# Expert gate of an audio tower: gate weights stationary in 32 columns instead of the tokens, logits turned by one transpose

**Trace summary.** The page is one execution under the profiler, slowest core; times in us unless marked ns, Lnnn a source line. Parts: engine busy times, 40 slices in busy tenths (PEclk is TensorE's granted clock), DMA queues, the critical chain, the costliest instruction groups (busy, mean ns, idle before and its releaser), DMA issues.

```text
span 1555.5 us, 39837 instructions
## 1 busy us (share of the span) xinstructions
PE 1525.1 (98%) x11469; PEld 1285.3 (83%) x11470; DVE 1007.5 (65%) x2934; ACT 929.8 (60%) x2131; POOL 867.1 (56%) x1079
## 2 busy tenths in 40 slices
PE   6999999999999999999999999999999999999997
PEld 3788888888888888888888888887778799999997
DVE  4567777677767677777677767678420147777775
ACT  4666666666666666666666666665433345555553
POOL 4555666665666665666665666662120026666665
PEclk9999999999999999999999999999999999999999
DMA  3001000011000011000011000001374323333332
GB/s 128 11 21 36 26 26 27 25 38 35 25 25 27 25 38 35 25 25 27 25 38 35 25 25 27 27 29 49 111 215 136 107 59 47 47 48 48 48 46 28
DMA packets 88129, 71.59 MB, mean 46 GB/s; under 512 B 10112, under 2 KB 79744, under 8 KB 87936
## 3 DMA queue, kind: packets, MB, share of 16 engines
q1 hardware_dynamic: 69616, 57.48, 12.9%
q0 software_dynamic: 17872, 13.01, 5.8%
q10 hardware_dynamic: 576, 0.27, 0.1%
HBM read 39.28 MB, written 32.10 MB: 46 GB/s over the span
## 4 chain that ended last, share of the span: by engine, by line
PE 96%; DVE 2%; ACT 1%; issue 0%; DMA 0%; POOL 0%; POOLq 0%; SPq 0%; ACTq 0%; DVEq 0%
PE side_ps L1059 16%; PE score_ps L1120 15%; PE side_ps L1089 7%; PE bank L1307 6%; PE score_ps L1307 6%; PE bank L1211 5%; PE bank L1140 5%; PE bank L1059 5%; PE side_ps L1090 3%; PE bank L1158 3%; PE bank L1319 3%; PE side_ps L1319 3%; PE score_ps L1195 3%; PE side_ps L1195 3%; PE bank L1162 3%; PE bank L1141 2%
## 5 line engine op out<-in xcount | busy, mean ns | idle before, releaser
L526 POOL TENSOR_TENSOR sq<-xl 128x374 f32<-128x374 f32 x240 | 194.1, 809 | 208.3 <-ACT xl L637 207.7
L1120 PE MATMUL score_ps<-xnT,wide 128*128 128x187 f32 x1512 | 305.3, 324 | 0.0
L895 DVE TENSOR_REDUCE neg_max<-score_ps 128x2 f32<-128x374 f32 x378 | 205.1, 543 | 144.7 <-PE score_ps L1120 135.3
L1120 PEld LDWEIGHTS score_ps<-xnT,wide 128*128 128x128 f32 x1512 | 244.3, 188 | 38.8 <-issue 0.6
L808 DVE COPY wide<-side_ps 128x374 f32<-128x374 f32 x253 | 138.3, 547 | 122.7 <-PE side_ps L1090 116.7
L637 ACT ACTIVATE xl<-side_ps,b_in_sb 128x374 f32<-128x374 f32 x248 | 142.0, 573 | 106.1 <-PE side_ps L1059 103.0
L574 POOL TENSOR_TENSOR z_sum<-z_sum,z 128x374 f32<-128x374 f32 x192 | 186.1, 993 | 14.7 <-ACT z L637 14.4
L609 POOL DMA_INDIRECT out_rows<-h_raw,tile_ids x76 | 118.8, 1563 | 78.4 <-DVE h_raw L1027 65.2
L672 ACT ACTIVATE wide<-score_ps,neg_max 128x187 f32<-128x187 f32 x378 | 136.2, 414 | 43.2 <-DVE neg_max L895 43.1
L1059 PE MATMUL side_ps<-xl,w_in_sb 128*128 128x374 f32 x372 | 154.8, 498 | 0.2
L1089 PE MATMUL side_ps<-xnT,q_sb 128*128 128x256 f32 x506 | 151.5, 381 | 1.5 <-DVE wide L808 0.9
(11 more groups left out here) (180 smaller groups left out, 3405.4 us busy)
## 6 DMA issues: line engine op xcount, KB each, us to landing
xin<-in_xT SPq DMA_DIRECT2D x31, 374.0 KB, 3.1
z<-sorted_rows SPq DMA_DIRECT2D x101, 66.0 KB, 1.8
xn2T_store<-xn2T SPq DMA_DIRECT2D x32, 187.0 KB, 2.9
sq<-xn2T_store SPq DMA_DIRECT2D x31, 192.0 KB, 2.4
h_store<-rows SPq DMA_DIRECT2D x32, 128.0 KB
wide<-in_w SPq DMA_DIRECT2D x16, 256.0 KB, 3.8
w_sb<-in_w SPq DMA_DIRECT2D x1, 2048.0 KB, 9.3
h_store<-rows SPq DMA_DIRECT2D x32, 59.0 KB
```

Source lines behind the costliest of these rows:

```text
L526: gp.tensor_tensor(sq[i][:, h, :], xl[i][:, h, :], xl[i][:, h, :], ALU.mult).then_inc(s["squared"], 1)
L895: dve.tensor_reduce(neg_max[0:score_rows(n), n % 4, :], scores_in(c, n), AX.X, ALU.max, negate=True)\
L1120: v = pe.matmul(out[:, t, :], q, xnT[p][:, half * HALF:half * HALF + TOK], start=True, stop=True)
```

**Old kernel.**

| | before |
|---|---|
| time, median of 3 | 1557.29 us (1557.13 to 1559.21) |
| the profiled execution: its own time | 1557.31 us |
| its span in the profile | 1555.5 us |
| granted TensorE clock, mean | 0.997 |
| TensorE matmul busy | 1525.1 us (98%) |
| TensorE weight loads busy | 1285.3 us (83%) |
| VectorE busy | 1007.5 us (65%) |
| ScalarE busy | 929.8 us (60%) |
| GpSimd busy | 867.1 us (56%) |
| the chain that ended last | PE 96%, DVE 2%, ACT 1% |

**Reference program.**

```python
h = _L0_tok_ref(x, ...)                      # token mixer, stride 2: 64 x 187 tokens of 128
h = h + _L0_attn_ref(_layernorm(h), Q, V)    # 8 heads
h = h + _L0_ffn_ref(_layernorm(h), ...)      # the gate is in here

def _L0_ffn_ref(x, gate_w, w1, w2, w3, sw1, sw2):
    xf = x.reshape(-1, D)
    logits = xf @ gate_w.T                   # D = 128, E = 8 experts
    wts, idx = jax.lax.top_k(logits, K)      # K = 1
    wts = jax.nn.softmax(wts, axis=-1)
    comb = jnp.einsum('nke,nk->ne', jax.nn.one_hot(idx, E, dtype=xf.dtype), wts)
    h = jax.nn.silu(jnp.einsum('nd,eid->nei', xf, w1)) * jnp.einsum('nd,eid->nei', xf, w3)
    y = jnp.einsum('nei,edi->nd', h * comb[:, :, None], w2)
    y = y + jax.nn.gelu(xf @ sw1.T, approximate=False) @ sw2.T
    return y.reshape(x.shape)
```

**Patch.** The gate's operands are exchanged. The 8 gate columns are padded with zeros to 32 and are the stationary operand; each of the three tiles of xn2T moves past them (128 columns) and gives 32 rows of a turned result, in free columns 374 to 501 of pv_ps, ahead of the weighted sums in step 3. VectorE copies the 96 x 128 block to SBUF, one transpose turns it into d_ps, and maximum and index read it there. The copy of the 24 logits to SBUF is gone. Routing moves from step 2 to 5, rank from 4 to 6, places from 5 to 7, second merge and second norm from 7 to 8, its variance from 8 to 9, its scaling from 9 to 10, its transposes from 10 to 11, their copy from step 11 to step 0 of the next iteration, the heads' second transposes from 6 to 7, and the scatters from 7 and 10 to 8 and 11.

```diff
--- before.py
+++ after.py
@@ -224,7 +224,8 @@
         ve2 = sb("ve2", [128, RT])
         rstd2 = sb("rstd2", [128, RT])
         xn2T = sb("xn2T", [128, PADDED])
-        logits = sb("logits", [128, RT, E])
+        gate_pad = sb("gate_pad", [128, 32])
+        lgT = sb("lgT", [32 * RT, 128])
         top = sb("top", [128, RT, 8])
         top_i = sb("top_i", [128, RT, 8], U32)
         top_f = sb("top_f", [128, RT])
@@ -346,7 +347,7 @@
             "qx_mm", "qx_ok", "xv_mm", "xv_ok", "h_kept",
             "score_mm", "max_ok", "exp_ok", "pT_tr", "pTA_ok", "pTB_ok", "pv_mm", "oT_ok", "oT_tr",
             "rden_ok", "attn_ok", "h2_ok", "stat2", "mean2", "var2_eps", "rstd2_ok", "xn2_ok",
-            "xn2_tr", "xn2T_ok", "gate_mm", "logits_ok", "top_ok", "topi_ok", "topf_ok",
+            "xn2_tr", "xn2T_ok", "gate_ready", "gate_mm", "lgT_ok", "lg_tr", "top_ok", "topi_ok", "topf_ok",
             "istop_ok", "chosen_ok", "rank_mm", "place_ok", "placeof_ok", "placef_ok", "placei_ok",
             "next_ok", "ids_stepped", "ids_ok", "pad_ok", "padded",
             "table_step", "table_ok",
@@ -552,7 +553,7 @@
                         for h in range(2):
                             gp.tensor_tensor(x_sq[:, h, :], xin[:, h, :], xin[:, h, :], ALU.mult)\
                               .then_inc(s["x_squared"], 1)
-                    if n == 8 and runs(d):
+                    if n == 9 and runs(d):
                         wait_apart(gp, s["mean2"], d * RT + RT, s["filled"])
                         gp.tensor_scalar(ve2[:, :], mv2[:, :, 1], EPS, None, ALU.add).then_inc(s["var2_eps"], 1)
                         wait(gp, s["var2_eps"], d + 1)
@@ -573,7 +574,7 @@
                             right = z[0] if k == 2 else z[i + 1]
                             gp.tensor_tensor(z_sum[:, h, :], left[:, h, :], right[:, h, :], ALU.add)\
                               .then_inc(s["z_added"], 1)
-                    if n == 7 and runs(e):
+                    if n == 8 and runs(e):
 
                         wait_apart(gp, scattered[par], (e - par) * (RT * 8), s["filled"])
                         wait_apart(gp, s["ids_stepped"], e, s["filled"])
@@ -583,7 +584,7 @@
                         wait_apart(gp, s["xn2_ok"], e * RT + RT, s["filled"])
                         wait_apart(gp, s["placei_ok"], e + 1, s["filled"])
                         scatter_rows(0, par)
-                    if n == 10 and runs(e):
+                    if n == 11 and runs(e):
                         for t in range(1, RT):
                             scatter_rows(t, par)
 
@@ -747,6 +748,7 @@
                 dve.memset(xv[p][:, :, :, HD:HD + 1], 1.0)
                 dve.memset(xv[p][:, :, :, HD + 1:VW], 0.0)
                 dve.memset(xv_tail[p][:, :, :, :], 0.0)
+            dve.memset(gate_pad[:, :], 0.0)
             dve.memset(rden[:, :], 0.0).then_inc(s["dve_const"], 1)
             dve.wait_ge(s["core_ready"], 1)
             dve.wait_ge(s["core_loaded"], 32)
@@ -816,12 +818,12 @@
 
             def choose(e):
 
-                wait_apart(dve, s["logits_ok"], e + 1, s["gp_const"])
+                wait_apart(dve, s["lg_tr"], e + 1, s["gp_const"])
                 for t in range(RT):
-                    dve.max(top[:, t, :], logits[:, t, :]).then_inc(s["top_ok"], 1)
+                    dve.max(top[:, t, :], d_ps[:, 32 * t:32 * t + E]).then_inc(s["top_ok"], 1)
                 wait_apart(dve, s["top_ok"], e * RT + RT, s["gp_const"])
                 for t in range(RT):
-                    dve.max_index(top_i[:, t, :], top[:, t, :], logits[:, t, :]).then_inc(s["topi_ok"], 1)
+                    dve.max_index(top_i[:, t, :], top[:, t, :], d_ps[:, 32 * t:32 * t + E]).then_inc(s["topi_ok"], 1)
                 wait(dve, s["topi_ok"], e * RT + RT)
                 dve.tensor_copy(top_f[:, :], top_i[:, :, 0]).then_inc(s["topf_ok"], 1)
                 wait(dve, s["topf_ok"], e + 1)
@@ -894,10 +896,10 @@
                         wait(dve, s["score_mm"], c * STEPS + n + 1)
                         dve.tensor_reduce(neg_max[0:score_rows(n), n % 4, :], scores_in(c, n), AX.X, ALU.max, negate=True)\
                            .then_inc(s["max_ok"], 1)
-                    if n == 1 and runs(e):
-                        wait(dve, s["gate_mm"], e + 1)
-                        dve.tensor_copy(logits[:, :, :], d_ps[:, 0:RT * E].rearrange("p (t e) -> p t e", t=RT))\
-                           .then_inc(s["logits_ok"], 1)
+                    if n == 0 and runs(e):
+                        wait(dve, s["xn2_tr"], e + 1)
+                        wait(dve, s["xn2T_stored"], e * 16)
+                        dve.tensor_copy(xn2T[:, :], d_ps[:, 0:PADDED]).then_inc(s["xn2T_ok"], 1)
                     if n == 0 and runs(c):
                         qx_copy(c, 7, par)
                     if n == 1 and runs(b):
@@ -905,8 +907,6 @@
                         pool(b, 1)
                     if n == 1 and runs(c):
                         values_copy(c, par)
-                    if n == 2 and runs(e):
-                        choose(e)
                     if n == 3 and runs(b):
                         wait(dve, s["h_out"], b + 1)
                         layernorm([h_raw[:, t, :] for t in range(RT)], st1, mv1, "stat1", "mean1", b)
@@ -916,36 +916,40 @@
 
                         wait(dve, s["pv_mm"], d * 2 + 2)
                         weighted_copy(1)
+                    if n == 4 and runs(e):
+                        wait(dve, s["gate_mm"], e + 1)
+                        dve.tensor_copy(lgT[:, :], pv_ps[0:32 * RT, COLS:COLS + 128]).then_inc(s["lgT_ok"], 1)
                     if n == 4 and runs(b):
                         wait(dve, s["rstd1_ok"], b + 1)
                         for t in range(RT):
                             dve.tensor_scalar(xn[:, t, :], h_raw[:, t, :], mv1[:, t, 0:1], rstd1[:, t:t + 1],
                                               ALU.subtract, ALU.mult).then_inc(s["xn_ok"], 1)
                     if n == 5 and runs(e):
+                        choose(e)
+                    if n == 7 and runs(e):
                         place_rows(e, par)
                     if n >= 6 and runs(b):
                         qx_copy(b, n - 6 + (n > 9), 1 - par)
-                    if n == 7 and runs(d):
+                    if n == 8 and runs(d):
                         merge(d, 1, 1 - par)
-                    if n == 7 and runs(d):
+                    if n == 8 and runs(d):
                         wait(dve, s["h2_ok"], d * 2 + 2)
                         layernorm([h2[1 - par][:, t, :] for t in range(RT)], st2, mv2, "stat2", "mean2", d)
-                    if n == 9 and runs(d):
+                    if n == 9 and runs(b):
+                        qx_copy(b, 4, 1 - par)
+                    if n == 10 and runs(c):
+
+                        wait(dve, s["pv_mm"], c * 2 + 1)
+                        weighted_copy(0)
+                    if n == 10 and runs(d):
                         wait(dve, s["rstd2_ok"], d + 1)
                         wait(dve, scattered[1 - par], (d - 1 + par) * (RT * 8))
                         for t in range(RT):
                             dve.tensor_scalar(rows[1 - par][:, t, 0:D], h2[1 - par][:, t, :], mv2[:, t, 0:1],
                                               rstd2[:, t:t + 1], ALU.subtract, ALU.mult).then_inc(s["xn2_ok"], 1)
-                    if n == 9 and runs(b):
-                        qx_copy(b, 4, 1 - par)
-                    if n == 10 and runs(c):
-
-                        wait(dve, s["pv_mm"], c * 2 + 1)
-                        weighted_copy(0)
-                    if n == 11 and runs(d):
-                        wait(dve, s["xn2_tr"], d + 1)
-                        wait(dve, s["xn2T_stored"], d * 16)
-                        dve.tensor_copy(xn2T[:, :], d_ps[:, 0:PADDED]).then_inc(s["xn2T_ok"], 1)
+                    if isinstance(it, int) and (it, n) == (0, 11):
+                        dve.wait_ge(s["attn_weights"], 48)
+                        dve.tensor_copy(gate_pad[:, 0:E], gate_sb[:, :]).then_inc(s["gate_ready"], 1)
 
             iterations(dve, step)
 
@@ -1043,6 +1047,8 @@
                 wait(pe, s["mix_act"], mix_free(a, u))
                 if u % 4 == 3 and not (isinstance(a, int) and a < 2):
                     wait(pe, s["oT_ok"], {3: a * 2 - 5, 7: a * 2 - 4, 11: a * 2 - 4, 15: a * 2 - 3}[u])
+                    if u == 7:
+                        wait(pe, s["lgT_ok"], a - 3)
                 if outer:
                     if isinstance(a, int) and a == 0 and u == 2:
                         pe.wait_ge(s["core_ready"], 2)
@@ -1140,6 +1146,27 @@
                     pe.transpose(dst[:, h, 0:128], keys_of(p[:, h, :]), ident[:, :])
                 pe.transpose(dst[:, :, 128:HALF], keys_of(p[0:TAILS, 2, :]), ident[0:TAILS, 0:TAILS])\
                   .then_inc(s["pT_tr"], 1)
+
+            def gate(e, a):
+
+                wait(pe, s["gate_ready"], 1)
```

(42 more changed lines are left out.)

**Estimate beforehand.** TensorE, busy 600.00 of 600 us, was taken to set the pace. Per pair 0.59 - 0.28 - 0.12 = 0.19 us saved, over 32 pairs 6 us in all, giving 1551.5 us, range 1547.5 to 1556.5.

**Outcome.** Run time went up by 2.2%.

The changed kernel takes 1591.49 us (median of 4 runs, 1590.09 to 1592.65) against 1557.55 us for the kernel before (its median of 4 runs): ratio 1.0216, 95% interval 1.0199 to 1.0232. It is 34 us slower.

What follows compares the result with a forecast made beforehand.

Steps and rivals of the forecast that it cites:

- the old gate: Removed from TensorE's stream: six gate records, three products in two passes each, costing 0.59 us a pair.
- the new one: Gate products beside the weighted sums: six records in three overlapping column groups, 0.22 to 0.35 us; logits' transpose 0.11 to 0.15.
- the column groups might not overlap: Strongest opposing case: six gate passes make 0.64 us, 0.75 with transpose against 0.59; kernel about 1562 us; slower given 0.1.
- beside the weighted sums the entry is paid already: New gate products stand next to the weighted sums, whose entry from full width already costs about 0.1 us.
- Rank, norm and head transposes only move: TensorE's rank, norm and head transposes change place only; no cost was given for them in the sum.
- one new link: Routing, logits' transpose to rank: VectorE needs about 1.5 us, TensorE has some 2.5 us of work between; no wait expected.
- VectorE has 432 us of work: Steady stretch of 600 us, TensorE busy throughout; the small copy and reading logits from PSUM fall in VectorE's slack.

**Why the prediction was wrong.**

The forecast was 1551.5 us, 6 us faster, with 1547.5 to 1556.5 as the range; measured were 1591.5.

**The main cause.** The change moves work of VectorE and GpSimd by a step, so that two groups of VectorE instructions come to run beside rows of GpSimd instructions that read SBUF, and VectorE is held there longer than before. Both groups stand just ahead of work that TensorE needs. The first is the scaling of the second norm, three instructions beside GpSimd's additions. Before, one of the three took over 0.8 us; now two take 1.01 each, and the group takes 2.43 us instead of 1.42. The second is VectorE's two pooling additions beside GpSimd's squares. In every second iteration the first of them takes 2.46 us instead of 0.58, and the group 2.72 us instead of 1.46.

With the squares made to wait for the pooling additions, nothing left out, the kernel took 1576.7 us in place of 1591.5. With GpSimd's additions of two steps cut to 8 columns as well (their sums are then incomplete), it took 1559.3. So 32 us of the loss of 34 go with the two collisions. Cutting the additions alone gave 4 us only (one run), since the pooling collision then came in every steady iteration. The cut also takes work off GpSimd, which is less clean than a wait. That the scaling was held, and not merely late, is seen in the length of its instructions, 1012 ns in the middle with the additions and 343 without, as each begins only after its waits are met.

The Trainium skill, SBUF — State Buffer, section "Who interferes with whom", says that VectorE and GpSimd share one pair of SBUF ports, that a VectorE copy or tensor_scalar in a two-port mode, or any VectorE instruction with two SBUF inputs against a GpSimd read, takes it exclusively, and that the later one blocks fully. The traces agree: scaling (one SBUF tensor) and pooling (two) both stretched, while score maxima and copies out of PSUM kept 0.53 to 0.55 us beside the same GpSimd work. It says also that whichever issues first has the pair for its whole instruction. The scaling fits that: an instruction that came up 0.04 us behind the start of a GpSimd addition of 0.97 us took 1.01. For the pooling addition the measurement goes further: its 2.46 us span a GpSimd instruction begun 0.13 us before it and the two behind that one, 0.83 us each, so VectorE was passed over twice while GpSimd had the next one ready.

**The gate's cost: right in kind, mis-sized.** The forecast put the old gate at 0.59 us, which stands, and the new one at 0.28 for the products and 0.12 for the transpose, a saving of 0.19 us a pair. Beside the weighted sums the products measured 0.22 and the transpose 0.09, a saving of 0.28; the changed kernel with the old form put back took 1598.5 us, so the form saves 7 us. The forecast named as its risk that the column groups might not overlap; they did, six records in 0.22 us.

**The place matters as much as the form.** With the new form alone in the old place the kernel took 1563.5 us, 0.39% slower than before. There the products took 0.35 us instead of 0.22, entering and leaving 32-column weights cost 0.09 us each, and the transpose, away from other transposes, 0.26 instead of 0.09. Together they came to 0.79 us against 0.66 for the old gate. The Trainium skill, TensorEngine Tiling (Array Packing), section "Key Properties", says that a change of tiling mode drains TensorE. The trace agrees in that 0.09 us are lost at each border; it shows the loss and not its cause. The forecast's remark that beside the weighted sums the entry is paid already was right: their entry costs 0.09 us before the change and after it.

**"Rank, norm and head transposes only move": this is the step that failed.** The forecast gave the moves no term in its sum. It counted TensorE's records and checked one new link, the routing behind the logits' transpose, by VectorE's durations. It did not ask what stands beside the moved VectorE and GpSimd work, and expected no wait. Routing was indeed no trouble: TensorE had no wait for the chosen mask between 300 and 900 us. The loss by distances between TensorE's starts in the steady stretch, against the kernel with both collisions taken away (33.30 us an iteration):

- 0.47 us before each transpose of the norm's rows, and 0.21 on average at it and the mixer product behind it;
- 0.83 before every second transpose of the pooled rows, with 0.03 at it, which is 0.43 an iteration.

That is 1.11 us, all of the difference to the changed kernel's 34.41.

**The moves cost something on TensorE too.** Even with both collisions gone the kernel took 1559.3 us, and not the 1551.5 of the forecast, although the gate saves more than was forecast. TensorE's own records lose 0.19 us where the heads' transposes left the place between scores and a mixer product, 0.09 before the rank and 0.08 behind it, less 0.11 that the old order lost elsewhere. That makes 0.25 us an iteration, nearly what the gate gives (0.28). The profile shows no wait for another engine there; why the new order costs this was not tried.

**The slack was read as an average.** The forecast took "VectorE has 432 us of work" in 600 as room. But in the kernel before VectorE's last copy of the values ended at 651.74 us and TensorE's transposes of the pooled rows, which wait for it, began at 652.22:

```profile
651.15 0.59 DVE L863 TENSOR_SCALAR xv_tail<-side_ps,tail_of 118x128 f32<-118x128 f32 x2
```

```profile
652.22 0.49 PE L1064 MATMUL side_ps<-ident,pooled 128*128 128x128 f32 x3
```

That is half a microsecond of room, and the pooling group grew by 1.26 us. The trace of the kernel before also held the warning: the same scaling took 332 ns at best and 1021 at worst, and in every steady iteration one of its three instructions took over 0.8 us.

**Open.** How much of the pooling collision comes from the gate leaving step 0 (the old gate's 0.59 us no longer stand ahead of the scores there, so the pooling additions can come earlier) and how much from the scatters moved next to the squares (GpSimd's first square starts when a scatter ends) was not tried apart. Nor is it known why the same row of squares holds the pooling addition in one iteration and not in the next. Putting the norm's variance, scaling and transposes back by a step while the merge stayed made 1678.6 us, for another reason: GpSimd waited 6.3 us an iteration for the mean.

**What to carry to other kernels.**

When a change moves work of VectorE or GpSimd in a tight pipeline, cost it by what runs beside it in its new place: for each VectorE copy or tensor_scalar from SBUF to SBUF, and each instruction with two SBUF inputs, look in the trace for its longest duration, not its mean, and for the row of GpSimd instructions that would meet it. A longer row can hold more instructions of a group: three scaling instructions beside two additions and a square took 1.42 us, beside four additions 2.43. The row is not all, since the same four squares cost the pooling group 1.48 us in one iteration and 2.72 in the next. A wait that keeps GpSimd back for the moment can gain more than it costs (here 15 us). When removing one collision changes nothing, look whether a second took its place before dropping the theory. And price a move of TensorE's own records too: here it cost nearly what the better gate gave.

**What the runs showed of the hardware.**

- A VectorE instruction with two SBUF inputs was held for the rest of a row of GpSimd instructions: 2.46 to 2.67 us instead of 0.34. In the changed kernel's other iterations it came up 0.45 us after the start of a GpSimd instruction and was let in after that one (0.61 us), and so was the next (0.22 us after a start, 0.96 us). In the long cases a GpSimd instruction had started 0.13 us before it, or started 0.1 us after it. What decides is not known.
- A VectorE tensor_scalar from SBUF to SBUF was held for one GpSimd addition at a time: 1.01 us instead of 0.33, twice in a row, beside additions of 0.97 us.
- Three fp32 products with 32-column weights and 128 moving columns cost 0.22 us beside other products with 32-column weights and 0.35 us alone, with 0.09 us lost at each border to full-width weights.
- A VectorE cast of 3 columns of indices took 518 ns on average in the changed kernel against 169 before, in its new place beside GpSimd's first additions; TensorE did not wait for the mask behind it between 300 and 900 us.
